# Early-fusion block on eight cores: no idle products ahead of one group of transposes, down products over 128 rows, four half transfers of weights under way

## The chip, the cores and the metric

The kernel runs on the 8 cores of one Trainium2 chip. Each core computes two of the 16 batches from beginning to end; the cores exchange nothing, and each reads its own copy of all weights from HBM. The metric is the device time in microseconds of the slowest core. A core has TensorE (PE in the profile, PEld for its weight loads), VectorE (DVE), ScalarE (ACT), GpSimd (POOL) and SyncE (SP, which here issues the transfers).

## The reference, cut to what matters

An image is cut into patches, the real part of a 2-D FFT of each is projected to 192 numbers, a class token and 128 text tokens join, and there are 325 tokens for each batch. Attention with 12 heads and rotary positions follows, then a soft mixture of 64 experts with 16 slots each (`phi`). The part at the end of the kernel is this:

```
Xs  = einsum('bmd,bmnp->bnpd', x, D)              # 64 experts x 16 slots, d = 192
hdn = layernorm(Xs, ln_g, ln_b)
hdn = gelu(einsum('bnpd,ndh->bnph', hdn, w1) + b1)   # h = 384
Ys  = einsum('bnph,nhd->bnpd', hdn, w2) + b2
Y   = einsum('bsd,bms->bmd', Ys, C)
```

All is float32. `w1` and `w2` have 64 matrices of 192 x 384 and 384 x 192, 18.9 MB each; every core reads both whole, 37.7 MB.

## The kernel before, in words

**Three phases.** The patch phase builds the tokens; the attention phase runs its two batches one after the other (`period`, first with u = 0, b = 0 and then u = 1, b = 1), with work for the next batch laid between; the dispatch and expert phase forms slots, runs the experts and combines. Each engine has its program written out in order, and semaphores tie them: a PE wait on `max_ready` is a wait for VectorE's maxima.

**The second q transposes.** For softmax without overflow, VectorE takes the maxima of all scores and writes their negatives beside the queries (`put_maxima`, lines 1105 to 1111, which ends with `max_ready`). The queries with the maxima are then transposed again on PE: `q_T_again` (line 729) calls `stack_T` for six pairs of heads. Ahead of its wait for `max_ready`, the first `stack_T` issues WARM_AGAIN = 6 idle products (`keep_warm`, line 675), whose result nobody reads. ScalarE copies the transposes out (line 958), and then the scores follow. Just ahead in PE's order stand the values and the first queries of the other batch (lines 658 and 659). This happens once for each batch.

**Experts in pairs of groups.** The 64 experts are worked off in 8 steps (NPAIR), each with 8 experts: four places of 32 columns (GE, EC), and at each place two experts, one in the upper and one in the lower 64 rows. A step is: `up` (line 1505, 24 products for w1 into two PSUM banks after a product for the bias in each), gelu on ScalarE (line 1712, one for each bank), `turn` (line 1538, two halves of three transposes and a copy by VectorE to `hT`), `down` (line 1551), a copy by ScalarE and a predicated copy by VectorE, and `combine` (line 1571). PE issues up(i+1), turn(i, 0), a part of combine(i-1), turn(i, 1), the rest of combine(i-1), down(i). In `down`, w2 lies in its slot with the first expert of a place in rows 0 to 63 and the second in rows 64 to 127, six values of h to a row; so a product is 64 rows by 32 columns, and there are 6 x 4 x 2 = 48 of them for a step. Each float32 product is two records in the profile.

**Transfers of weights.** Each of the 32 loads (16 of w1, 16 of w2; `LOADS` gives their order) brings 4 experts into a slot in two halves (PARTS) of 128 rows of 4,608 bytes, 589,824 bytes each. w1 has 8 slots (RING1), w2 has 7 (RING2), most of them laid over space that earlier phases leave. SP issues all halves in order (`load`, line 1990): for a load it first waits until the slot is free (lines 1892 and 1899 in BESIDE_UP: until an up or a down has read it), and ahead of each half, until the half UNDER_WAY = 3 before it has landed (`part_landed`, line 2004). In the attention phase it is two (IN_ATTENTION). That a whole load is there SP tells PE by `landed`, when it has waited for the load's second half; PE waits for `landed` in `up_bias` and in `down`. Of the 32 loads, 8 are issued in the attention phase, 6 in the dispatch and 18 (BESIDE_UP, 36 halves) beside the experts.

Of the kernel before, what the change touches and what calls it, by code (L numbers as in the profile page):

```python
# [25 lines left out]
P = 128  # L26
D = 192
DB = D - P
# [18 lines left out]
HID = 2 * D  # L47
# [51 lines left out]
class Alloc:  # L99

    def __init__(self, nc, ctx, tag):
        self.nc, self.ctx, self.tag = nc, ctx, tag
# [434 lines left out]
def attention_phase(nc, attn, hb, h2, phis, phi_in, phiT, sq, pn, tokens, lg0, late_in, weights):  # L537
# [4 lines left out]
    with ExitStack() as ctx:  # L542
        a = Alloc(nc, ctx, "at")
        ident, identb, identr, mask, rope, wa, wb = (attn[n] for n in ATTN_TENSORS)
# [10 lines left out]
        half = a.sb("half", [P, SLOTS_PER])  # L555
# [16 lines left out]
        max_ready = a.sem("max_ready")  # L572
# [10 lines left out]
        block = ctx.enter_context(nc.Block())  # L583

        VN, SN = 70, 94
        WARM_FIRST, WARM_AGAIN = 10, 6
        WARM_PAIR, WARM_MIDDLE, WARM_LAST, WARM_SCORES, WARM_OUT = 1, 2, 3, 4, 3
        V_FIRST = 19
        V_ALONE = 15
# [45 lines left out]
        def _(pe):  # L635
# [36 lines left out]
            def keep_warm(o, n):  # L672

                for _ in range(n):
                    pe.matmul(o[:, 0:D], ident[:], wa[:, 0, :], start=True, stop=True)  # L675

            def stack_T(u, first, p, warm=0, sources=()):

                o = s.take()
                pe.wait_ge(s_freed, s.free())  # L680
                keep_warm(o, warm)
                for sem, n in sources:
                    pe.wait_ge(sem, n)
                for t in range(QT):
                    mm = pe.transpose(o[:, t * P:t * P + P].bitcast(F32R),  # L685
                                      stk[u][:, t, first + 2 * p:first + 2 * p + 2, :].bitcast(F32R), identr[:].bitcast(F32R))
                mm.then_inc(s_filled, 1)
# [40 lines left out]

            def q_T_again(b, u):

                stack_T(u, 0, 0, WARM_AGAIN, ((max_ready, b + 1),))
                for p in range(1, PAIRS):
                    stack_T(u, 0, p)
                at["q2"] = s.n
                assert s.n == S_AGAIN[b], (s.n, "again")
# [115 lines left out]
            def period(b, u, prepare=True, transpose=True):  # L851
# [6 lines left out]
                if prepare:  # L858
                    values(w, (2,))
                    queries_keys(w, 0)  # L860
                q_T_again(b, u)
                if prepare:
                    queries_keys(w, 1)
# [377 lines left out]
EC = B * SLOTS_PER  # L1241
# [3 lines left out]
def dispatch_expert_phase(nc, xsT, hb, phis, gb_in, ident, lg, e1T, xs0, e2s, weights, tokens, ident2, sel, b1f, b2f, b1s, b2s, swap,  # L1245
# [3 lines left out]
    with ExitStack() as ctx:  # L1249
        a = Alloc(nc, ctx, "di")  # L1250
# [3 lines left out]
        half = a.sb("half", [P, ST])  # L1254
# [23 lines left out]
        hbank, tbank, ybank, cbank = (mbank, sbank[2]), sbank[3], (sbank[0], sbank[1]), vbank  # L1278
# [4 lines left out]
        h_filled, h_used = a.sem("h_filled"), a.sem("h_used")  # L1283
# [54 lines left out]
        def halves_in(i):  # L1338

            return [j for j in (2 * i, 2 * i + 1)]  # L1340
# [61 lines left out]
        def _(pe):  # L1402
            keep_clock(pe, mbank, ident, 5)
            for k in range(2):
                for t in range(DT):
                    c0 = k * P + t * HALF
                    mm = pe.transpose(vbank[2][:, c0:c0 + HALF], gb_in[:, k, :, t:D:DT], ident[0:HALF, 0:HALF])  # L1407
# [92 lines left out]
            def bias(o, rows, q, n):  # L1500

                pe.matmul(o[:, 0:n], sel[q % SELS][:].bitcast(F32R),
                          rows[:].bitcast(F32R), start=True, stop=True, skip_group_check=True)
# [34 lines left out]
            def turn(i, half):  # L1538

                n = 2 * i + half  # L1540
                if half == 0:
                    pe.wait_ge(h_used, 2 * i + 2)
                if n == 0:
                    pe.wait_ge(s_freed, RING + SN - 2)
                if n >= 1:
                    pe.wait_ge(t_read, n)
                for t in range(DT):
                    mm = pe.transpose(tbank[:, t * P:t * P + P], hid[i % 2][:, :, DT * half + t:HID:HT2], ident[:])  # L1548
                mm.then_inc(t_filled, 1)

            def down(i):

                if i == 0:
                    pe.wait_ge(s_freed, RING + SN)
                if i >= 1:
                    pe.wait_ge(ys_ready, B * i)
                for k in range(2):
                    bias(ybank[k], b2s, 2 * i + k, D)
                pe.wait_ge(t_read, 2 * i + 2)
                pe.wait_ge(weights.landed, in_order(2, halves_in(i)))  # L1560
                for t in range(HT2):
                    for e in range(GE):
                        w = weights.w2s[(2 * i + e // 2) % RING2]
                        for k in range(2):
                            r = slice(DB * k, DB * k + DB)
                            mm = pe.matmul(ybank[k][EC * e:EC * e + EC, 0:D], hT[r, t, EC * e:EC * e + EC],  # L1566
                                           w[r, e % 2, D * t:D * t + D], start=False, stop=(t == HT2 - 1),
                                           skip_group_check=True)
                mm.then_inc(y_filled, 1)

            def combine(i, ts):
# [47 lines left out]
            for i in range(NPAIR):  # L1619
                if i + 1 < NPAIR:  # L1620
                    up(i + 1, (0, 1, 2))
                if i == 0:
                    slots_T(1, 1)
                turn(i, 0)
                if i >= 1:
                    combine(i - 1, (0,))
                turn(i, 1)
                if i >= 1:
                    combine(i - 1, (1, 2))
                down(i)  # L1630
# [287 lines left out]
GE = 4  # L1918
PAIR_E = 2 * GE
NPAIR = N_EXP // PAIR_E  # L1920
DT = 3
HT2 = 6
WROW = D * HID // DB
HALVES = 2 * NPAIR
RING1, RING2 = 8, 7
# [5 lines left out]
class Weights:  # L1931
# [4 lines left out]


    def __init__(self, nc, ctx, w1, w2):
        self.w1, self.w2 = (x.rearrange("n a b -> (n a b)").rearrange("(j e r f) -> j r e f", e=2, r=P, f=WROW)
                            for x in (w1, w2))  # L1940
        a = Alloc(nc, ctx, "wt")
        self.nc, self.started = nc, 0
        self.part_in = [a.sem(f"part_in{q}") for q in range(2 * PARTS)]
        self.landed = a.sem("landed")
        self.w1s, self.w2s = [], []
# [28 lines left out]
                           ident2[:, n:n + PAIR_E - 1:2].unsqueeze(2).to_broadcast([P, GE, EC]))  # L1974


PARTS, UNDER_WAY, IN_ATTENTION = 2, 3, 2
FIRST_LOADS = [(1, 0), (1, 1), (2, 0), (2, 1), (1, 2), (1, 3), (2, 2), (2, 3)]
IN_DISPATCH = [(k, j) for j in range(EARLY, EARLY + 3) for k in (1, 2)]
BESIDE_UP = [(1, 8), (1, 9), (1, 7), (1, 10), (2, 7), (2, 8), (1, 11), (2, 9), (1, 12), (1, 13), (2, 10), (2, 11),  # L1980
# [4 lines left out]
def in_order(k, js):  # L1985

    return max(LOADS.index((k, j)) for j in js) + 1


def load(eng, w, k, j, under_way):  # L1990

    assert LOADS[w.started // PARTS] == (k, j)
    dst, src = (w.w1s[j % RING1], w.w1[j]) if k == 1 else (w.w2s[j % RING2], w.w2[j])
    for q in range(PARTS):
        behind_landed(eng, w)
        part_landed(eng, w, w.started - under_way)
        eng.dma_start(dst[:, q, :], src[:, q, :]).then_inc(w.part_in[w.started % (2 * PARTS)], 16)
        w.started += 1


def part_landed(eng, w, n):

    if n >= 0:
        eng.wait_ge(w.part_in[n % (2 * PARTS)], 16 * (n // (2 * PARTS) + 1))


def behind_landed(eng, w):

    n = w.started - UNDER_WAY
    part_landed(eng, w, n)  # L2010
    if n >= 0 and n % PARTS == PARTS - 1:
        eng.sem_inc(w.landed, 1)  # L2012
# [9 lines left out]
def load_w1(eng, w, j, under_way=UNDER_WAY):  # L2022

    load(eng, w, 1, j, under_way)


def load_w2(eng, w, j, under_way=UNDER_WAY):

    load(eng, w, 2, j, under_way)


def fusion_kernel(nc, i, out):
# [3 lines left out]
    with ExitStack() as all_ctx:  # L2036
# [30 lines left out]
        with ExitStack() as ctx:  # L2067
# [19 lines left out]
            with ExitStack() as early:  # L2087
# [13 lines left out]
                        i[tok + "proj_b"], i[tok + "cls_token"], i[tok + "position_embeddings"], i["c_dft"], hb, h2,  # L2101
                        f["phi"], phi_in, attn, attn_in, pt_early)
            attention_phase(nc, attn, hb, h2, phis, phi_in, phiT, sq, pn, tokens, lg0, late_in, weights)

        phi_ctx.close()
# [47 lines left out]
```

## Time and profile before

| | |
|---|---|
| median of 3 runs | 284.75 us (282.58 to 285.04) |
| profiled execution | 285.47 us |
| its span, slowest core | 283.9 us |
| spans of the eight cores | 277.1 to 283.9 us |
| PE busy | 248.1 us (87%) |
| PEld busy | 188.1 us (66%) |
| DVE busy | 133.9 us (47%) |
| ACT busy | 101.7 us (36%) |
| POOL busy | 52.1 us (18%) |
| transferred | 42.76 MB |

The profiled execution's own time is 1.6 us longer than the span from its first to its last instruction. Busy times are averages over phases with different limits; which engine or transfer ends a stretch is read from the chain of waits and from windows of the trace. A float32 product shows as two records, and the ends of pipelined products are modelled. The transfers' share in a window is the mean busy share of the core's 16 DMA engines.

### The profile page before, as it was taken

The numbers are of one execution on the slowest core, as the hardware profiler recorded it, in microseconds if no ns is written. First come the engines' busy times: TensorE is split into PE (matmuls) and PEld (weight loads), VectorE is DVE, ScalarE is ACT, GpSimd is POOL, SyncE is SP. The second block draws the span as 40 slices with busy tenths as digits, with TensorE's granted clock in tenths as the row PEclk, the third lists the DMA queues.
The fourth block names the chain that finished last, engine by engine and source line by source line (L and its number), as shares of the span: only waits on it lengthen the run. The fifth ranks groups of instructions, "written<-read, shape, count | busy, mean of one in ns | idle before, by whom it ended". The sixth has DMA issues, their size and how long they took to land. (4 is left out here: it accounts for less than half of the span.)

```text
span 283.9 us, 7207 instructions; the slowest of 8 cores (277.1 to 283.9 us)
## 1 busy us (share of the span) xinstructions
PE 248.1 (87%) x2675; PEld 188.1 (66%) x2675; DVE 133.9 (47%) x345; ACT 101.7 (36%) x224; POOL 52.1 (18%) x95
## 2 busy tenths in 40 slices
PE   7998999999989889899899899988889998638663
PEld 2587976877757668555886798965666665424552
DVE  6337525677586675214584478785121211101113
ACT  2123057751565533752357576342111110101000
POOL 7011101000016861000060002236122330000000
PEclk9999999999999999999999999999999999987999
DMA  6686003000375502757000655579889798889812
GB/s 105 78 135 173 4 5 79 2 0 2 80 250 172 172 0 49 214 172 235 1 2 0 175 161 166 154 201 286 258 267 328 251 293 262 298 263 303 294 64 72
DMA packets 14739, 42.76 MB, mean 151 GB/s; under 512 B 1813, under 2 KB 6442, under 8 KB 14706
## 3 DMA queue, kind: packets, MB, share of 16 engines
q1 hardware_dynamic: 14076, 41.90, 50.2%
q10 hardware_dynamic: 630, 0.40, 0.7%
q8 instruction: 22, 0.36, 0.5%
q14 instruction: 11, 0.09, 0.1%
HBM read 41.80 MB, written 0.50 MB: 149 GB/s over the span
## 5 line engine op out<-in xcount | busy, mean ns | idle before, releaser
L1102 DVE TENSOR_REDUCE at_mx<-at_vbank 128x1 f32<-128x326 f32 (+2 forms) x44 | 22.4, 555 | 8.5 <-PE at_vbank L722 8.4
L1854 DVE COPY all_lg<-di_sbank 128x384 f32<-128x384 f32 x16 | 8.9, 557 | 29.4 <-PE di_sbank L1548 29.4
L1858 DVE COPY_PREDICATED ys<-all_second,di_sbank 128x192 f32<-128x192 int32 x16 | 5.1, 370 | 35.5 <-ACT ys L1720 35.5
L1720 ACT COPY ys<-di_sbank 128x192 f32<-128x192 f32 x16 | 4.3, 323 | 45.9 <-PE di_sbank L1566 45.9
L1582 PE MATMUL di_vbank<-ys,e2s 128*128 128x193 f32 (+1 forms) x96 | 18.3, 329 | 2.7 <-DVE ys L1858 2.7
L1582 PEld LDWEIGHTS di_vbank<-ys,e2s 128*128 128x128 f32 (+1 forms) x96 | 14.7, 177 | 3.7 <-issue 3.2
L1566 PE MATMUL di_sbank<-wt_w_slot,all_lg 64*32 64x192 f32 x480 | 13.0, 324 | 4.7 <-SPq L2012 4.0
L958 ACT CAST at_qT<-at_sbank 128x384 fp32r<-128x384 f32 x24 | 10.5, 493 | 17.1 <-PE at_sbank L685 17.1
L1712 ACT ACTIVATE hid<-di_mbank 128x384 f32<-128x384 f32 x8 | 3.9, 490 | 30.4 <-PE di_sbank L1518 30.4
L1566 PEld LDWEIGHTS di_sbank<-wt_w_slot,all_lg 64*32 64x32 f32 x480 | 10.3, 105 | 5.4 <-issue 5.1
L1548 PEld LDWEIGHTS di_sbank<-all_ident,hid 128*128 128x128 f32 x48 | 7.8, 229 | 8.3 <-issue 8.3
L685 PE MATMUL at_sbank<-attn_identr,attn_stk 128*128 128x128 f32 x108 | 12.6, 256 | 0.1
L384 PEld LDWEIGHTS pt_bank<-pt_wemb,pt_img 112*128 112x128 f32 (+1 forms) x64 | 12.3, 254 | 0.2
L384 PE MATMUL pt_bank<-pt_wemb,pt_img 112*128 112x192 f32 (+1 forms) x64 | 12.5, 353 | 0.0
L1548 PE MATMUL di_sbank<-all_ident,hid 128*128 128x128 f32 x48 | 10.4, 326 | 2.0 <-DVE all_lg L1854 2.0
L1783 DVE TENSOR_REDUCE di_nms<-di_sbank 128x1 f32<-128x325 f32 x16 | 7.9, 491 | 8.4 <-PE di_sbank L1431 8.3
L685 PEld LDWEIGHTS at_sbank<-attn_identr,attn_stk 128*128 128x128 f32 x108 | 10.5, 141 | 1.6 <-issue 1.0
L675 PE MATMUL at_sbank<-attn_wa,all_ident 128*128 128x192 f32 x58 | 11.0, 334 | 0.3 <-ACT at_qT L958 0.3
L1518 PE MATMUL di_mbank<-late,xsT 64*32 64x384 f32 x24 | 6.2, 653 | 5.3 <-SPq L2012 5.3
L1367 POOL TENSOR_TENSOR di_srstd<-di_svar,di_half 128x4 f32<-128x4 f32 x4 | 4.1, 1031 | 36.4 <-DVE di_svar L1800 36.4
L1654 ACT ACTIVATE late<-di_sbank,di_nms 128x325 f32<-128x325 f32 x16 | 8.4, 531 | 6.5 <-DVE e2s L1786 6.5
L722 PE MATMUL at_vbank<-at_kT,at_qT 48*128 48x326 f32 (+2 forms) x72 | 10.2, 344 | 0.0
(303 smaller groups left out, 629.8 us busy)
## 6 DMA issues: line engine op xcount, KB each, us to landing
wt_w_slot<-in_L_ffn_w_dram SPq DMA_DIRECT2D x36, 576.0 KB, 5.8
late<-in_L_ffn_w_dram SPq DMA_DIRECT2D x12, 576.0 KB, 5.9
after_phi<-in_L_ffn_w_dram SPq DMA_DIRECT2D x8, 576.0 KB, 6.4
all_lg<-in_L_ffn_w_dram SPq DMA_DIRECT2D x4, 576.0 KB, 6.1
w1last<-in_L_ffn_w_dram SPq DMA_DIRECT2D x4, 576.0 KB, 6.4
pt_img<-in_x_dram SPq DMA_DIRECT2D x6, 196.0 KB, 7.3
phi_in<-in_L_ffn_phi_dram SPq DMA_DIRECT2D x1, 768.0 KB, 6.9
pt_pw_a<-in_L_tok_proj_w_dram SPq DMA_DIRECT2D x1, 216.0 KB, 3.0
```

The costliest lines, as they stand in the source:

```text
L384: mm = pe.matmul(bank[u * 2 + t][0:r, 0:D], px, wemb[:, p, :], start=(p == 0), stop=(p == PWS - 1))
L675: pe.matmul(o[:, 0:D], ident[:], wa[:, 0, :], start=True, stop=True)
L685: mm = pe.transpose(o[:, t * P:t * P + P].bitcast(F32R), stk[u][:, t, first + 2 * p:first + 2 * p + 2, :].bitcast(F32R), identr[:].bitcast ...
L722: mm = pe.matmul(o[:, j * keys:(j + 1) * keys], qT[u][r:r + MROW, h // 2, t * P:t * P + P].bitcast(F32R), kT[u][r:r + MROW, h // 2, 0:keys ...
L958: act.copy(dst[:, p, :].bitcast(F32R), o[:, 0:LP].bitcast(F32R)).then_inc(s_freed, 1)
L1102: dve.tensor_reduce(mx[u][:, t, h0:h0 + 2 * n - 1:2], o[:, 0:n * keys].rearrange("p (n k) -> p n k", n=n), AX.X, ALU.max).then_inc(v_freed, 1)
L1548: mm = pe.transpose(tbank[:, t * P:t * P + P], hid[i % 2][:, :, DT * half + t:HID:HT2], ident[:])
L1566: mm = pe.matmul(ybank[k][EC * e:EC * e + EC, 0:D], hT[r, t, EC * e:EC * e + EC], w[r, e % 2, D * t:D * t + D], start=False, stop=(t == HT ...
L1582: mm = pe.matmul(cbank[t][0:r, b * (D + 1):(b + 1) * (D + 1)], e2s[b][:, i, t * P:t * P + r], ys[:, b, i % YS, :], start=(i == 0 and b == ...
L1654: act.activation(e1T[:, n, :], o[:, 0:L], ACT.Exp, bias=nms[u][:, n:n + 1]).then_inc(s_freed, 1)
L1783: dve.tensor_reduce(nms[u][:, n:n + 1], o[:, 0:L], AX.X, ALU.max, negate=True)
L1854: dve.tensor_copy(hT[:, DT * half:DT * half + DT, :], tbank[:, 0:HID].rearrange("p (t c) -> p t c", t=DT)).then_inc(t_read, 1)
```

## The change

Three edits. The idle products ahead of the second q transposes are given for each batch, none for the first and six for the second. UNDER_WAY goes from 3 to 4, so that a half is issued when the half four before it has landed; the count of semaphores for halves (four) stays. And w2 is laid out otherwise: each half of a load (two experts) is copied so that a row of a slot holds three values of h of the first expert and then three of the second, so that all 384 values of h of an expert fill 128 rows by three. A row thus arrives as two pieces of 2,304 bytes from two places in HBM. `down` then has products of 128 rows by 32 columns, 2 x 3 x 4 = 24 for a step, one bank after the other. `turn` transposes the hidden values of one expert of each place in each half, and its half 0 waits for the first gelu alone, half 1 for the second.

```diff
-        WARM_FIRST, WARM_AGAIN = 10, 6
+        WARM_FIRST, WARM_AGAIN = 10, (0, 6)
...
-                stack_T(u, 0, 0, WARM_AGAIN, ((max_ready, b + 1),))
+                stack_T(u, 0, 0, WARM_AGAIN[b], ((max_ready, b + 1),))
...
-                if half == 0:
-                    pe.wait_ge(h_used, 2 * i + 2)
+                pe.wait_ge(h_used, 2 * i + half + 1)
...
-                    mm = pe.transpose(tbank[:, t * P:t * P + P], hid[i % 2][:, :, DT * half + t:HID:HT2], ident[:])
+                    mm = pe.transpose(tbank[:, t * P:t * P + P], hid[i % 2][:, half, t:HID:DT], ident[:])
...
-                for t in range(HT2):
-                    for e in range(GE):
-                        w = weights.w2s[(2 * i + e // 2) % RING2]
-                        for k in range(2):
-                            r = slice(DB * k, DB * k + DB)
-                            mm = pe.matmul(ybank[k][EC * e:EC * e + EC, 0:D], hT[r, t, EC * e:EC * e + EC],
-                                           w[r, e % 2, D * t:D * t + D], start=False, stop=(t == HT2 - 1),
-                                           skip_group_check=True)
+                for k in range(2):
+                    for t in range(DT):
+                        for e in range(GE):
+                            w = weights.w2s[(2 * i + e // 2) % RING2]
+                            c = WROW // 2 * k + D * t
+                            mm = pe.matmul(ybank[k][EC * e:EC * e + EC, 0:D], hT[:, DT * k + t, EC * e:EC * e + EC],
+                                           w[:, e % 2, c:c + D], start=False, stop=(t == DT - 1), skip_group_check=True)
...
+        self.w2 = w2.rearrange("n a b -> (n a b)").rearrange("(j e k r f) -> j r e k f", e=2, k=2, r=P, f=WROW // 2)
...
-PARTS, UNDER_WAY, IN_ATTENTION = 2, 3, 2
+PARTS, UNDER_WAY, IN_ATTENTION = 2, 4, 2
...
-        eng.dma_start(dst[:, q, :], src[:, q, :]).then_inc(w.part_in[w.started % (2 * PARTS)], 16)
+        dst_q, src_q = dst[:, q, :], src[:, q]
+        if k == 2:
+            dst_q = dst_q.rearrange("r (k f) -> r k f", k=2)
+        eng.dma_start(dst_q, src_q).then_inc(w.part_in[w.started % (2 * PARTS)], 16)
```

## Rows read from the trace of the kernel before

**Rows 1.** First line of the page: span, and the range over the cores.
```profile
span 283.9 us, 7207 instructions; the slowest of 8 cores (277.1 to 283.9 us)
```

**Rows 2.** Chain that ended last, in time: start us, us, what.
```profile
181.30 3.96 PE di_sbank L1484 x24
185.49 4.84 DMA late<-in_L_ffn_w_dram
...
198.35 5.80 DMA wt_w_slot<-in_L_ffn_w_dram
...
266.62 6.37 DMA wt_w_slot<-in_L_ffn_w_dram
```

**Rows 3.** SP's own waits: line, on what, us in total, times, longest.
```profile
SPq L2004 <- DMA wt_w_slot<-in_L_ffn_w_dram: 54.7, 29, 4.1
...
SPq L1899 <- PE di_sbank L1518: 1.6, 1, 1.6
```

**Rows 4.** Windows: us, busy of PE, PEld, DVE, ACT, POOL; PEclk, DMA share, GB/s.
```profile
198.00:268.00 70.00, 56.05 (x1100) 38.96 (x1100) 11.60 (x27) 8.83 (x26) 10.44 (x23) 0.95 0.87 283
```

**Rows 5.** Timeline, first q_T_again: start us, us, engine, line, operation, [idle before].
```profile
70.34 0.22 DVE L1110 SCALAR_TENSOR_TENSOR attn_stk<-at_mx,attn_stk 128x36 fp32r<-128x36 f32 x1
70.49 2.11 PE L675 MATMUL at_sbank<-attn_wa,all_ident 128*128 128x192 f32 x12
...
72.31 2.03 PE L685 MATMUL at_sbank<-attn_identr,attn_stk 128*128 128x128 f32 x18
...
72.90 2.39 ACT L958 CAST at_qT<-at_sbank 128x384 fp32r<-128x384 f32 x6 [3.13 <-PE at_sbank L685]
...
75.81 0.56 DVE L1065 TENSOR_TENSOR at_rot<-at_vbank,attn_rope 128x384 f32<-128x384 f32 x1 [2.11 <-PE at_vbank L659]
```

**Rows 6.** Window around the first q_T_again, columns as in rows 4.
```profile
64.00:76.00 12.00, 12.00 (x80) 9.41 (x80) 8.07 (x19) 3.19 (x8) 0.63 (x2) 1.00 0.05 8
```

**Rows 7.** Half transfers of L1997: 70 to 140 us, then 190 to 270.
```profile
DMA to landing us min/median/max: 4.0/5.1/7.6
...
DMA to landing us min/median/max: 5.2/6.1/7.7
```

**Rows 8.** Windows of the transfers, columns as in rows 4.
```profile
159.50:163.50 4.00, 4.00 (x34) 3.97 (x33) 1.87 (x2) 2.84 (x7) 0.00 (x0) 1.00 0.98 287
187.00:193.00 6.00, 5.89 (x79) 4.37 (x80) 4.52 (x16) 2.04 (x4) 3.17 (x4) 1.00 0.98 273
...
210.00:220.00 10.00, 8.75 (x168) 5.74 (x161) 1.75 (x4) 1.42 (x4) 2.35 (x5) 1.00 0.94 319
250.00:260.00 10.00, 4.66 (x66) 1.58 (x50) 0.64 (x2) 0.54 (x2) 0.00 (x0) 0.66 0.93 314
```

**Rows 9.** Line L240, phi's issue on SP: ns min/median/max.
```profile
L240 SPq DMA_DIRECT2D phi_in<-in_L_ffn_phi_dram x1: 432/432/432, 22.0 to 22.0; - x1
```

**Rows 10.** Timeline of pairs in the expert loop, columns as in rows 5.
```profile
215.51 0.49 ACT L1712 ACTIVATE hid<-di_mbank 128x384 f32<-128x384 f32 x1 [3.98 <-PE di_sbank L1518]
...
223.61 0.67 PE L1548 MATMUL di_sbank<-all_ident,hid 128*128 128x128 f32 x3
...
229.29 0.44 PE L1502 MATMUL di_mbank<-all_b1s,sel 128*128 128x384 f32 x1
...
237.60 0.45 PE L1502 MATMUL di_mbank<-all_b1s,sel 128*128 128x384 f32 x1
```

**Rows 11.** Windows of the image and phi loads, columns as in rows 4.
```profile
4.00:12.00 8.00, 8.00 (x37) 3.41 (x35) 4.65 (x8) 2.23 (x5) 2.00 (x10) 1.00 0.82 106
25.00:27.00 2.00, 2.00 (x10) 2.00 (x10) 1.82 (x7) 1.59 (x1) 1.04 (x1) 1.00 0.76 253
```

**Rows 12.** Last down products and attended values (timeline); loads of L782 (by line).
```profile
273.20 2.18 PE L1566 MATMUL di_sbank<-wt_w_slot,all_lg 64*32 64x192 f32 x96 [1.34 <-SPq L2012]
...
85.78 1.21 PE L782 MATMUL at_vbank<-at_probs,attn_vaug 128*32 128x326 f32 x24
...
L782 PEld LDWEIGHTS at_vbank<-at_probs,attn_vaug x72: 106/110/110, 85.8 to 128.8; 128*32 128x32 f32 x72
```

More of the change, by code:

```diff
@@ L1938, in __init__ @@
     def __init__(self, nc, ctx, w1, w2):
-        self.w1, self.w2 = (x.rearrange("n a b -> (n a b)").rearrange("(j e r f) -> j r e f", e=2, r=P, f=WROW)
-                            for x in (w1, w2))
+        self.w1 = w1.rearrange("n a b -> (n a b)").rearrange("(j e r f) -> j r e f", e=2, r=P, f=WROW)
+        self.w2 = w2.rearrange("n a b -> (n a b)").rearrange("(j e k r f) -> j r e k f", e=2, k=2, r=P, f=WROW // 2)
         a = Alloc(nc, ctx, "wt")
```

## The prediction

> **What bounds the kernel now.** I began with the head of the page: the core shown needs 283.9 us from first to last instruction, the quickest of the eight 277.1 [rows 1]. So the metric is that of the unluckiest core. The profiled run took 285.47 us, 1.6 more than its span and 0.7 over the median of 284.75; the sum below is made against 285.47 and then set down by 0.7.
>
> Next the chain of waits, which says what ended last [rows 2]. Up to 185.26 us it is TensorE; from 185.49 it is one weight transfer after another, and only when the last has landed (266.62 + 6.37 = 272.99) come the last down products, the copies, the last combine and the store. From 198.35, where every link has the same form, to 272.99 there are 12 links, each the landing of one half transfer of the three under way, so 36 half transfers in 74.64 us: **2.07 us per half of 589,824 bytes**. The waits of SP say the same: it waits nearly always on a landing (L2004), and on up products (L1899) once, for 1.6 us [rows 3]; free slots do not hold it. Over 198 to 268 us the DMA engines are busy 0.87 of the time and move 283 GB/s, TensorE is busy 56 of 70 us [rows 4]. So the end is set by the pace of the transfers, and 13% of the DMA engines' time is empty.
>
> **The change, part by part.**
>
> *Six idle products out of the first batch.* At the first q_T_again the queries end, and TensorE starts twelve records of L675 (two for each product) at 70.49 and the first transposes at 72.31 [rows 5]. What the transposes need, the maxima, is written by VectorE's L1110 from 70.34 for 0.22 us, so it is there at 70.56. Without the products the transposes can start at 70.56 and some 0.1 for the signal: 72.31 - 70.66 = **1.65 us**. Does it reach the end? ScalarE had waited 3.13 us for these transposes, so it moves along. VectorE idles 2.11 us, from 73.70, until the next queries come (75.81); moved to 74.16 these still come after it is free. POOL and SP wait on those two. No load that arrives at a fixed time is waited for from here to 185 us, so I take the whole 1.65, and 0 as the poor end. The clock was at its upper level before, beside and behind them (1.00, that is 2.4 GHz [rows 6]); the engine did real products before 70.49 and goes straight on with transposes, so I price the clock at nothing and keep its loss for a rival.
>
> *Four halves under way.* A half's landing took 5.1 us in the median where two were under way (70 to 140 us) and 6.1 with three [rows 7]: 2.55 and 2.03 us per half. If the fourth again adds 1.0 us, it is 7.1 / 4 = 1.78, a gain of 36 x 0.29 = 10.4 us; that is the good end. Against it stand stretches where several halves had been issued together and the engines were never empty: at a share of 0.98 they moved only 287 and 273 GB/s [rows 8], the latter 2.16 us per half, a loss of 3.2; that is the poor end. Steady stretches at 0.94 and 0.93 moved 319 and 314 [rows 8]. I cannot tell which kind a queue of four will be, and take the mean of the four, 298 GB/s or 1.98 us: 36 x 0.094 = **3.4 us** gained. The message that a load has landed is given one half later in SP's program, behind the same slot wait; it then stands behind one more issue, 0.43 us if as long as that of phi [rows 9], which goes out some two us before it, so nothing. The four halves issued around 185 to 187 us change little: the next one still waits for the first up products. TensorE covers the faster pace: from the bias products of one step to those of the next took 8.31 us where nothing held it (229.29 to 237.60), against 8 x 2.07 = 16.6 us of transfers for the same step; with 237.60 as the start of the seventh step it could be at the last down products near 257, where they now start at 273.20 [rows 10].
>
> *w2 in pieces of 2,304 bytes.* Each w2 half has 256 pieces of half the length; 18 of the 36 halves are w2. No row shows this length. On the kind side stand the phi pieces of 768 bytes, 253 GB/s at a share of 0.76, so 333 at full share or 36.9 ns each [rows 11]; the weight rows cost 4,608 x 16 / (283 / 0.87) = 227 ns. On the straight line between them two pieces of 2,304 cost 226: nothing. On the hard side stands 4 to 12 us, mostly image rows of 896 bytes: 106 GB/s at 0.82, 111 ns each; on the line from there two cost 310, 83 more, and eight such rows on each engine at the present share are 0.76 us per w2 half, 13.7 in all. The phi transfer is nearer in kind (128 partitions, one queue in order), so I take **0.4 us**, 3% of the hard end. Issuing phi's 1,024 pieces held SP 0.43 us; SP has two us for a half.
>
> *Down products over 128 rows.* 24 products instead of 48, so 48 records of 96. Before, eight tiles of 64x32 worked side by side, twelve records after one another on each: 2.18 us [rows 12]. After, four tiles of 128x32 have again twelve each. The attended values (L782) have that shape: 24 records, on each of four tiles 2 x (326 + 198 + 70) columns, in 1.21 us. At that rate 12 x 192 columns take 2.35 us, at the old one 2.18; only the last group's are on the path, the rest stand beside transfers. I take 0, ends 0 and +0.2. The Trainium skill (TensorE: Matmul & The Clock Gate, Part 3, What overlaps and what doesn't) says that weight loads run beside products only when their row groups differ; four tiles of 128 rows share all row groups, so by it each of twelve rounds would show a load of 110 ns and the sum be 1.3 us worse. The 24 records of L782, with loads of that length, in 1.21 us speak against that rule.
>
> *Turns by expert half.* Half 0 waits for one gelu instead of two, half 1 has a wait of its own for the second, ahead of the rest of the combine and the down products. The gelus of a step lie 7 us ahead of its first transposes (215.51 and 223.61 [rows 10]), so neither wait holds: nothing.
>
> **Sum:** -1.65 - 3.4 + 0.4 + 0 = -4.65. The profiled 285.47 becomes 280.8, the median 284.75 becomes **280.1**.
>
> **Rivals.** *The queue was full enough.* The stretches at 0.98 speak for it, the step from two to three and the 13% empty against it. Then only the idle products count: 284.75 - 1.65 + 0.4 = 283.5.
>
> *Every piece has its own price* (the side of slower). If a piece pays as image rows do, at each w2 transfer between 190 and 273 us, and the fourth half fills nothing, it is 284.75 - 1.65 + 13.7 = 296.8. It is slower than before once the mean pace passes 2.07 + 1.65 / 36 = 2.12 us per half, and by over 1% from 2.20. The phi rows speak against it.
>
> *The engines fill up.* At full share and the rate of the best stretch, 319 / 0.94 = 339 GB/s, a half takes 1.74 us: 36 x 0.33 = 11.9 gained, 271.6. The Trainium skill (HBM Reference, Specifications) gives about 358 GB/s for each core while both of a pair stream; by that a half takes 1.65 us and the time would be near 268, where TensorE's own work would begin to bind. No stretch here reaches it.
>
> *The clock falls.* If TensorE drops to 1.2 GHz behind 70 us, it costs about half of a low stretch: the only one shown, a mean of 0.66 over 250 to 260 us, where TensorE was busy 4.66 of 10 us [rows 8], is 6.8 us long, so 3.4 lost. The forecast becomes 283.5. Against it: no such pause arises at 70 us.
>
> **How the numbers follow.** About 1% (2.85 us) is what a measurement of this kernel can tell from no change: under 281.9 or over 287.6. Forecast 0.57, with its own range of 277 to 283 from half to one and a half of the DMA term and the ends of the small ones; full queue 0.23; priced pieces 0.09; filled engines 0.06; clock 0.05. Below 281.9 lie 0.54 of the forecast's and the filled engines: 0.60. Above 287.6 lie the priced pieces and a bit of the poor end of the queue: 0.10. The rest is 0.30. The range from 276.0 to 285.2 leaves out the filled engines, the priced pieces and about 0.05 beside them.
>
> **What would show it.** No L675 record at the first q_T_again and transposes near 70.66; the load behind them 1.65 us earlier; the chain from 185 us still made of transfers, each link some 7.9 us and four halves long, a share above 0.92 and near 298 GB/s in the steady stretch; landings near 7.9 us; last down products of 2.2 to 2.35 us; start of the last down products near 268.5 on the slowest core. Wrong would be: a share above 0.95 at 283 GB/s or less (full queue), a lower rate over w2 halves than over w1 (priced pieces), waits of SP on up or down products in place of landings, or a granted clock under 1.00 between 70 and 80 us.

## The result, and the profile after

The changed kernel takes **275.89 us** in the median of 4 runs (275.21 to 276.70), against 284.89 for the kernel before beside it: a ratio of 0.971, with a 95% interval from 0.964 to 0.978, so on 284.75 some 8.2 us less (6.3 to 10.2). One of the four runs of the kernel before in that comparison was disturbed (300.71) and is left out of the ratio. The forecast was 280.1: the direction holds, the gain is 1.8 times the 4.65 us of the sum. 275.89 lies just under the low end of the range (276.0); 284.75 times the ratio, 276.5, lies just inside.

The head of the page, its row of TensorE and its queue of instructions (packets, MB, share); then the window that covers most of the transfers (columns as in rows 4):

```profile
span 275.2 us, 6423 instructions; the slowest of 8 cores (271.2 to 275.2 us)
...
PE 245.3 (89%) x2279; PEld 184.0 (67%) x2279; DVE 134.0 (49%) x345; ACT 101.9 (37%) x224; POOL 52.1 (19%) x95
...
q8 instruction: 19, 0.31, 0.5%
```

```profile
198.00:262.00 64.00, 54.42 (x761) 36.80 (x761) 11.99 (x28) 9.06 (x26) 9.92 (x22) 0.95 0.99 313
```

The DMA engines are no longer empty for 13% of the time: the share rose from 0.87 to 0.99, the rate from 283 to 313 GB/s [rows 4].

The first q_T_again, timeline as in rows 5:

```profile
70.60 0.22 DVE L1110 SCALAR_TENSOR_TENSOR attn_stk<-at_mx,attn_stk 128x36 fp32r<-128x36 f32 x1
...
70.96 1.95 PE L685 MATMUL at_sbank<-attn_identr,attn_stk 128*128 128x128 f32 x18
...
71.48 2.40 ACT L958 CAST at_qT<-at_sbank 128x384 fp32r<-128x384 f32 x6 [1.45 <-PE at_sbank L685]
...
74.38 0.56 DVE L1065 TENSOR_TENSOR at_rot<-at_vbank,attn_rope 128x384 f32<-128x384 f32 x1 [0.41 <-PE at_vbank L659]
```

The transposes start 0.14 us behind the maxima (70.82) where they had started 1.75 behind them [rows 5]; ScalarE waits 1.45 us in place of 3.13, VectorE 0.41 in place of 2.11.

The end of the chain of waits, as in rows 2:

```profile
185.65 9.77 DMA late<-in_L_ffn_w_dram
...
195.60 7.43 DMA wt_w_slot<-in_L_ffn_w_dram
...
250.00 7.88 DMA late<-in_L_ffn_w_dram
...
258.09 2.19 PE di_sbank L1565 x48
260.41 0.55 ACT ys L1718 x2
...
264.58 2.13 PE di_sbank L1565 x48
```

It is still a chain of landings, but now with links of four halves: 8 of them from 195.60 to 257.88, so 32 halves in 62.28 us, 1.95 us each on this core. Behind it the chain is TensorE's and its helpers' for 14 us, and then the store's: the landing at 257.88 releases the down products of the seventh step, and the last ones at 264.58 come behind TensorE's own work. On the slowest core of the kernel before a landing released the very last products [rows 2, 12], and so it did on four more; on cores 0, 2 and 5 they too came behind TensorE's own work.

### The profile page after: what moved, and what is told of

Read it like the earlier page. It is cut to its first block, busy times and chain, and to the rows that moved or that the text cites. A ratio compares the mean times of both kernels' runs of the same rounds, so it can differ in the third digit from the quotient of the medians.

```text
span 275.2 us, 6423 instructions; the slowest of 8 cores (271.2 to 275.2 us)
## 1 busy us (share of the span) xinstructions
PE 245.3 (89%) x2279; PEld 184.0 (67%) x2279; DVE 134.0 (49%) x345; ACT 101.9 (37%) x224; POOL 52.1 (19%) x95
## 4 chain that ended last, share of the span: by engine, by line
DMA 26%; PE 18%; DVE 2%; issue 2%; ACT 1%; SPq 1%; DVEq 0%; ACTq 0%
DMA wt_w_slot<-in_L_ffn_w_dram 11%; DMA late<-in_L_ffn_w_dram 6%; PE di_sbank L1484 6%; DMA after_phi<-in_L_ffn_w_dram 3%; PE di_sbank L530 3%; DMA w1last<-in_L_ffn_w_dram 3%; DMA all_lg<-in_L_ffn_w_dram 2%; PE di_sbank L1470 2%; PE di_sbank L1431 2%; PE di_sbank L1565 2%; PE di_mbank L1965 1%; PE di_vbank L1580 1%; DVE all_h L1867 1%; DVE ys L1856 0%; ACT ys L1718 0%
## 5 line engine op out<-in xcount | busy, mean ns | idle before, releaser
L1565 PE MATMUL di_sbank<-wt_w_slot,all_lg 128*32 128x192 f32 x240 | 14.4, 344 | 3.4 <-SPq L2013 2.7
L1565 PEld LDWEIGHTS di_sbank<-wt_w_slot,all_lg 128*32 128x32 f32 x240 | 9.8, 114 | 5.4 <-issue 3.7
L1547 PEld LDWEIGHTS di_sbank<-all_ident,hid 128*128 128x128 f32 x48 | 6.9, 201 | 8.1 <-issue 8.1
L1547 PE MATMUL di_sbank<-all_ident,hid 128*128 128x128 f32 x48 | 9.4, 305 | 2.1 <-DVE all_lg L1852 2.1
L722 PE MATMUL at_vbank<-at_kT,at_qT 48*128 48x326 f32 (+2 forms) x72 | 10.2, 344 | 0.0
L1348 POOL TENSOR_TENSOR di_xr<-xsT 128x192 f32<-128x192 f32 x14 | 7.3, 542 | 13.8 <-PE di_sbank L1518 10.3
L675 PE MATMUL at_sbank<-attn_wa,all_ident 128*128 128x192 f32 x46 | 8.9, 336 | 0.3 <-ACT at_qT L958 0.3
```

The lines of the kernel that those rows point to most:

```text
L722: mm = pe.matmul(o[:, j * keys:(j + 1) * keys], qT[u][r:r + MROW, h // 2, t * P:t * P + P].bitcast(F32R), kT[u][r:r + MROW, h // 2, 0:keys ...
L1547: mm = pe.transpose(tbank[:, t * P:t * P + P], hid[i % 2][:, half, t:HID:DT], ident[:])
L1565: mm = pe.matmul(ybank[k][EC * e:EC * e + EC, 0:D], hT[:, DT * k + t, EC * e:EC * e + EC], w[:, e % 2, c:c + D], start=False, stop=(t == D ...
```

## The experiments

Eleven kernels. A time is the median of 6 to 12 executions (two in experiments 8 and 9); a ratio is to the kernel before on the same chip, with its 95% interval, and a gain in us is that ratio taken on 284.75. The **theory** at the start was that the fourth half alone brought what the sum missed; the **rival** that the new w2 layout, with its turns and products, did.

**1. The idle products alone.**

```diff
 kernel before
-        WARM_FIRST, WARM_AGAIN = 10, 6
+        WARM_FIRST, WARM_AGAIN = 10, (0, 6)
```

> Only the six idle products of the first batch are gone; three halves under way and the old down products stay. Theory (the fourth half brought what the sum missed, about 7 us in place of 3.4): the idle products are worth 1.65 us, so some 283.2 against 284.9 for the kernel before (ratio 0.994), and TensorE's transposes start near the maxima. Rival (the idle products are worth more, as every later load moves with them): 280 to 281 (ratio 0.983 to 0.986).

Measured: 282.3 us, ratio 0.9955 [0.9928, 0.9982], 1.3 us. The transposes start at 70.95, 0.14 behind the maxima. So the products are worth what was priced, or a bit less by the end.

**2. The fourth half alone.**

```diff
 kernel before
-PARTS, UNDER_WAY, IN_ATTENTION = 2, 3, 2
+PARTS, UNDER_WAY, IN_ATTENTION = 2, 4, 2
```

> Only the fourth half under way is added; idle products, w2 pieces of 4,608 bytes, turns and down products are as before. Theory: 36 halves at about 1.90 us in place of 2.07 to 2.10, a gain near 7 us, so 277 to 279 (ratio 0.973 to 0.98). Rival (the fourth half is worth the 3.4 us of the sum, and the new w2 layout with its turns and down products brings the rest): 281 to 282 (ratio 0.986 to 0.99). Rival (the queue was full enough): 284 to 285.5.

Measured: 280.82 us, ratio 0.9912 [0.9883, 0.9942], 2.5 us: the theory's 7 us are not there, and by the time alone it looks as if the fourth half were worth little. The windows from 200 to 250 us say otherwise. This is the slowest core's, at 318 GB/s; the mean of the eight is 326, where the kernel before has 292 and the changed one 317:

```profile
200.00:250.00 50.00, 42.47 (x794) 27.70 (x778) 7.65 (x18) 6.20 (x18) 9.93 (x22) 0.91 0.99 318
```

A half takes 589,824 / 326 = 1.81 us in place of 2.02, so 36 of them gain 7.6 us. Where did 5 of them go? The chain of waits of this run no longer holds one landing behind 200 us. It is TensorE all the way, with pieces called "issue" among it, time in which the engine waited for nothing that the profile shows:

```profile
209.14 2.11 PE di_sbank L1566 x96
212.60 4.11 issue
216.71 0.80 PE di_sbank L1518
...
237.93 0.79 issue
...
244.49 2.17 issue
246.66 0.65 PE di_mbank L1518
...
268.90 2.19 PE di_sbank L1566 x96
```

TensorE's waits from 205 to 262 us, the same run (line, on what, us in total, times, longest):

```profile
PE di_sbank L1518 <- issue: 4.1, 1, 4.1
PE di_mbank L1518 <- issue: 2.2, 1, 2.2
PE di_vbank L1582 <- issue: 0.8, 1, 0.8
PE di_sbank L1548 <- DVE all_lg L1854: 0.8, 5, 0.2
```

TensorE waits for no weights at all. It stops three times, 7.1 us, in the middle of a group of products whose first ones had just run, and its last down products start at 268.90, 8 us behind the end of the last weight transfer (260.83). What arrives in the stop at 212.60? The queues in its first 1.8 us and in the rest of it:

```profile
q1 hardware_dynamic: 137, 0.56, 96.3%
```

```profile
q1 hardware_dynamic: 190, 0.78, 99.6%
q8 instruction: 1, 0.02, 2.5%
```

A packet of the queue "instruction" lies in the stop, among 327 packets of weights. The new **theory**: TensorE's program is brought in by blocks through the same DMA engines, and a block that stands behind weight transfers comes too late. The page of the kernel before has this, against the rows of the changed one above:

```profile
PE 248.1 (87%) x2675; PEld 188.1 (66%) x2675; DVE 133.9 (47%) x345; ACT 101.7 (36%) x224; POOL 52.1 (18%) x95
...
q8 instruction: 22, 0.36, 0.5%
```

q8 shows 22 packets in 0.36 MB before, 16 KB each, and 19 after the change, which has 2 x (2675 - 2279) = 792 fewer instructions on TensorE. The Trainium skill (Runtime: NRT & Kernel Launch, Instruction fetch mechanics) says blocks of 16 KiB with 256 instructions, which agrees (792 / 256 = 3.1); that crossing a block's end is mostly hidden does not agree with the 4.11 us here. A stop also costs more than its length, for the clock falls behind it: products of L1518 take 0.48 us at 212.12 and 0.84 at 217.30, and the granted clock from 210 to 220 us is 0.83 in the mean.

All traces together tie the stops to these packets. From 190 us on, the kernel before and experiments 1, 2, 5, 7 and 8, the ones with 96 records of down products for a step, show 137 stops of 0.35 us or more over all their cores (two of them in experiment 8). Every one ends 0.9 to 1.6 us, in the median 1.4, behind the end of a packet of the instruction queue, also where that packet had ended before the stop began. In the changed kernel and experiments 3, 4, 6, 9, 10 and 11, with 48 records, no core shows one. A packet itself takes about 1 us whether the DMA engines are full or nearly empty (median 0.95 us in this run, 1.15 in experiment 8, from 208 to 256 us), so it is its start that comes late.

The stops are not new with the fourth half. In the kernel before, with three under way and a share of 0.86 to 0.92, TensorE stops as well, on all eight cores, 1.1 to 5.1 us in all on each. TensorE's waits from 205 to 262 us, its slowest core and then core 1:

```profile
PE di_sbank L1518 <- issue: 1.1, 1, 1.1
```

```profile
PE di_sbank L1518 <- issue: 3.6, 1, 3.6
PE di_mbank L1518 <- issue: 1.1, 1, 1.1
```

There the weights hide them: the last weight transfer ends only 0.6 to 1.2 us before the last down products start. In experiment 1 the stops sum to 0.4 to 8.1 us on a core, and on the one with 8.1, its slowest, they already set the end: its last weights are there 4.0 us early, those of the others 0.6 to 0.7. In experiment 2, with four halves, the weights are there 4.7 to 8.0 us early on every core, and what was hidden is paid.

**3. Three under way in the changed kernel.**

```diff
 kernel after
-PARTS, UNDER_WAY, IN_ATTENTION = 2, 4, 2
+PARTS, UNDER_WAY, IN_ATTENTION = 2, 3, 2
```

> The changed kernel with three halves under way in place of four; no idle products, the new w2 pieces, turns and down products stay. Theory (fourth half about 7 us, layout nothing): 282 to 284 (ratio 0.991 to 0.997), the same as without idle products alone. Rival (the layout brings some 3.5 us): 279 to 280.5 (ratio 0.98 to 0.985). Rival (pieces of 2,304 bytes cost something that the fourth half hides): above 285.

Measured: 281.75 us, ratio 0.9941 [0.9915, 0.9967], 1.7 us, as the theory had it. With three under way the new layout brings 0.4 us over experiment 1, less than the intervals tell apart. With 48 records TensorE waits for landings (L2013) and on no core for "issue", but the transfers still end last (0.6 us before the last down products start, on every core), so little comes of it:

```profile
PE di_mbank L1518 <- SPq L2013: 5.3, 2, 3.0
PE di_sbank L1565 <- SPq L2013: 3.2, 1, 3.2
```

**4. The idle products put back.**

```diff
 kernel after
-        WARM_FIRST, WARM_AGAIN = 10, (0, 6)
+        WARM_FIRST, WARM_AGAIN = 10, (6, 6)
```

> The changed kernel with the six idle products of the first batch put back; four halves under way and the new w2 layout stay. Theory: 1.65 us above the changed kernel's 275.9, so 277.5 (ratio 0.974 to the kernel before). Rival (the idle products are worth more): 279 to 281 (ratio 0.98 to 0.986).

Measured: 276.69 us, ratio 0.9768 [0.9734, 0.9802], 6.6 us. Experiment 2 and this one differ in the w2 layout, the turns and the down products alone, and by 4.1 us. So an edit that is worth nothing that can be told from noise with three halves under way is worth 4 us with four, when the transfers no longer cover the stops.

**5 and 6. The down products taken out of it, and alone.** The first has the old `down` in the changed kernel, the second the new `down` in the kernel before with four under way; pieces and turns stay as they were there. (This expectation and the later ones count records, two to a product: 96 and 48 for a step.)

```diff
 5: kernel after; 6: kernel before, UNDER_WAY = 4, the other way round
-                for k in range(2):
-                    for t in range(DT):
-                        for e in range(GE):
...
-                            mm = pe.matmul(ybank[k][EC * e:EC * e + EC, 0:D], hT[:, DT * k + t, EC * e:EC * e + EC],
-                                           w[:, e % 2, c:c + D], start=False, stop=(t == DT - 1), skip_group_check=True)
+                for t in range(HT2):
+                    for e in range(GE):
...
+                            mm = pe.matmul(ybank[k][EC * e:EC * e + EC, 0:D], hT[r, t, EC * e:EC * e + EC],
+                                           w[r, e % 2, D * t:D * t + D], start=False, stop=(t == HT2 - 1),
+                                           skip_group_check=True)
```

> The changed kernel with the old 96 down products over 64 rows put back; no idle products, four under way, the new w2 pieces and the new turns stay (the old products meet the new layout, so the output is not the reference's; only the time is read). Theory (TensorE's longer program stops for blocks of its own instructions while four halves fill the DMA engines): it stops in the middle of groups again, 1 to 4 us at a time near 212 and 242 us, the last down products start some 5 us behind the last landing, and the time is 278.5 to 280.5 (ratio 0.982 to 0.987 to the kernel before). Rival (the new w2 pieces or the turns bring the gain): as the changed kernel, 275.5 to 277 (ratio 0.969 to 0.973). On both, landings keep a pace of 1.80 to 1.90 us per half.

> The kernel before with four halves under way and only the 48 down products over 128 rows; idle products, w2 pieces of 4,608 bytes and the old turns stay (the new products meet the old layout, so the output is not the reference's; only the time is read). Theory (fewer TensorE instructions, so no stop for them): as the changed kernel with its idle products back, 276 to 277.5 (ratio 0.973 to 0.98), no idle time inside a group of up products. Rival (pieces and turns bring it): as with the fourth half alone, 280 to 281.5 (ratio 0.988 to 0.993).

Measured: with the old products 283.26 us (executions from 279.21 to 287.12), ratio 0.989 [0.9816, 0.9964]; with the new ones alone 276.46 us, ratio 0.9734 [0.9695, 0.9772]. The first lies above the 278.5 to 280.5 that were expected: on its slowest core the stops sum to 8.6 us and the last down products start 11 us behind the last landing, not 5. So pieces and turns bring nothing that shows, and the down products all of it. TensorE's waits from 205 to 262 us, experiment 5 and then 6:

```profile
PE di_mbank L1518 <- issue: 4.6, 2, 2.7
PE di_sbank L1565 <- issue: 4.0, 2, 2.2
```

```profile
PE di_mbank L1518 <- SPq L2011: 3.0, 1, 3.0
PE di_sbank L1566 <- SPq L2011: 2.7, 2, 1.7
```

**7. The same count of instructions in the new shape.** Is it the products over 64 rows that are slow, or their number? Here each product over 128 rows is split into two of 96 columns, so that a step has 96 records again.

```diff
 kernel after
-                            mm = pe.matmul(ybank[k][EC * e:EC * e + EC, 0:D], hT[:, DT * k + t, EC * e:EC * e + EC],
-                                           w[:, e % 2, c:c + D], start=False, stop=(t == DT - 1), skip_group_check=True)
+                            for d in (0, D // 2):
+                                mm = pe.matmul(ybank[k][EC * e:EC * e + EC, d:d + D // 2],
+                                               hT[:, DT * k + t, EC * e:EC * e + EC],
+                                               w[:, e % 2, c + d:c + d + D // 2], start=False, stop=(t == DT - 1),
+                                               skip_group_check=True)
```

> The changed kernel with each of the 48 down products over 128 rows split into two of 96 columns: the same shape of rows and the same columns in all, but 96 products and 96 weight loads again for each step, as many as the kernel before had. Theory (the number of TensorE instructions is what costs, through the blocks in which they are brought in): idle stretches of 1 to 4 us inside groups come back and the time is 278.5 to 283 (ratio 0.982 to 0.998). Rival (products over 64 rows are what was slow): 275.5 to 277.5 (ratio 0.97 to 0.977).

Measured: 282.84 us, ratio 0.9944 [0.9906, 0.9982]. The whole gain of the fourth half is gone, with 2663 records of products and 22 packets of instructions again. Its chain of waits:

```profile
216.64 1.86 PE di_sbank L1566 x80
218.50 3.06 issue
221.56 0.89 PE di_sbank L1566 x15
```

A group of down products stops after 80 of 95 shown records, with weights, inputs and banks all there, and goes on 3.06 us later. So the shape is not what costs; it is the number of instructions, or the pace at which a group uses them up, which the split doubles with it.

**8 and 9. Nearly empty DMA engines.** From the tile (1, 10) on each load brings 512 bytes of a row (of the first piece alone for the new w2 layout); the steps' work is unchanged.

```diff
 8: kernel before, UNDER_WAY = 4 (9: the like in the kernel after)
+THIN = 128
...
-        eng.dma_start(dst[:, q, :], src[:, q, :]).then_inc(w.part_in[w.started % (2 * PARTS)], 16)
+        n = THIN if w.started >= PARTS * LOADS.index((1, 10)) else WROW
+        eng.dma_start(dst[:, q, 0:n], src[:, q, 0:n]).then_inc(w.part_in[w.started % (2 * PARTS)], 16)
```

> The kernel before with four halves under way, but from the tile (1, 10) on each load brings 128 elements of a row in place of 1,152 to 1,152 x 4 bytes wide pieces (most weights stay those of earlier tiles, so the output is not the reference's; the steps' work on all engines is the same). This shows TensorE's steps beside nearly empty DMA engines. Theory (a block of instructions comes late because it stands behind weight transfers): no idle time over 0.7 us inside a group of products behind 205 us, end near 252 to 258. Rival (TensorE uses instructions up faster than blocks come even then): idle stretches of 1 us and more stay at the same instructions, end above 258.

> The same thin loads from the tile (1, 10) on in the changed kernel (the output is not the reference's; only the time is read): TensorE's steps with 48 down products. Theory (late blocks come from the transfers): within 2.5 us of the old down products with thin loads, of which 1.65 are the idle products. Rival (blocks come late by themselves): 5 us or more below it.

Measured: 271.22 us with the old down products, 267.96 with the new. The end that was expected for the first, 252 to 258 us, was at least 13 us too low: TensorE's steps alone take longer than I had thought. By its time the rival would have come true, but the stops, which the two differ in, say otherwise. TensorE's waits from 205 to 256 us with the old products, and the queue of instructions over the whole run:

```profile
PE di_vbank L1582 <- DVE ys L1858: 1.0, 1, 1.0
PE di_sbank L1548 <- DVE all_lg L1854: 0.9, 6, 0.2
```

```profile
q8 instruction: 22, 0.36, 0.6%
```

As many blocks and no stop, though TensorE is busy 49.15 of the 50 us from 200 to 250. Of the other seven cores two show a single stop each, 0.4 us and 0.9 us, both near 206.5, where the last whole halves have just landed (share from 202 to 207 us 0.90 and 0.81); behind it no core stops, at a share of some 0.3. So a block comes late where it meets weight transfers. The two runs differ by 3.3 us, of which 1.65 are the idle products; the prices of the expectation (2.5, or 5 and more) leave it between, nearer the theory. The last down products, old and new:

```profile
258.76 2.20 PE di_sbank L1566 x96
```

```profile
255.75 2.13 PE di_sbank L1565 x48
```

This is TensorE's own floor: the new products alone would end 8 us below the changed kernel, the old ones 5 us below it.

**10. Six halves under way** (with eight semaphores for them).

```diff
 kernel after
-PARTS, UNDER_WAY, IN_ATTENTION = 2, 4, 2
+PARTS, UNDER_WAY, IN_ATTENTION, RINGP = 2, 6, 2, 8
```

> The changed kernel with six halves under way (eight semaphores in place of four for them). Theory: the share is already 0.96 to 1.0 with four, so the pace moves from 1.86 to 1.75 to 1.85 us at best and TensorE's tail comes up behind it: 273 to 276.5 (ratio 0.96 to 0.972). Rival (every further half again fills what three left, 0.19 us per half): below 271. Rival (a deeper queue makes instruction blocks wait longer, and TensorE stops again): above 278.

Measured: 275.65 us, ratio 0.9729 [0.9688, 0.977], the changed kernel's time. The eight cores move 324 GB/s in the mean from 200 to 250 us against 317, at a share of 1.00, and behind the landing at 248.96 TensorE and its helpers hold the chain:

```profile
237.89 11.07 DMA w1last<-in_L_ffn_w_dram
249.16 0.82 PE di_mbank L1518
...
263.38 2.13 PE di_sbank L1565 x48
```

With four the engines are full; more only makes a landing longer (10.8 us in the median from 190 to 270 us, 7.5 with four).

**11. No idle products in the second batch either.**

```diff
 kernel after
-        WARM_FIRST, WARM_AGAIN = 10, (0, 6)
+        WARM_FIRST, WARM_AGAIN = 10, (0, 0)
```

> The changed kernel without the six idle products at the second batch's q transposes either. Theory (as in the first batch, transposes start about 1.6 us earlier, and the path to 185 us moves with them): 274 to 275 (ratio 0.962 to 0.967). Rival (something else is late there, or the granted clock falls behind the pause): 275.5 to 278 (ratio 0.97 to 0.976).

Measured: 276.0 us, ratio 0.9724 [0.9689, 0.9758]: nothing gained. In the second batch the idle products end where the maxima are ready; in the changed kernel they run from 104.93 to 107.15, VectorE's L1110 from 106.86 to 107.08, the transposes from 107.23. Without them TensorE stands still for 2.23 us, and then the clock is at its lower level (0.50, that is 1.2 GHz):

```profile
106.93 2.50 PE L685 MATMUL at_sbank<-attn_identr,attn_stk 128*128 128x128 f32 x18 [2.23 <-DVE attn_stk L1110]
```

```profile
107.00:110.00 3.00, 3.00 (x20) 2.88 (x21) 1.69 (x10) 2.38 (x6) 0.85 (x1) 0.50 0.00 0
```

That is the clock rival of the prediction, at the other batch. In the first one no such pause arises, and from 64 to 76 us the clock of the changed kernel is 1.00.

None of the nine kernels that bring all weights beats the changed kernel by more than the intervals tell.

## Why the prediction was right, and by how much it was wrong

**What bounds the kernel: right.** On the slowest core the end was set by the pace of the transfers, and the 13% of empty engine time was to be had. That TensorE, with its stops, already ended last on three of the other cores was not seen.

**Idle products, 1.65 us: right.** 1.75 - 0.14 = 1.61 us by the traces, 1.3 [0.5, 2.1] by experiment 1. The clock cost nothing there, as priced.

**Four halves, 3.4 us: the mis-sized term.** Over 200 to 250 us the mean core moves 317 GB/s in the changed kernel and 292 before, so 1.86 and 2.02 us per half: 36 x 0.16 = 5.8 us; the fourth half alone, with the old pieces, reads 326 GB/s and 7.6 us. The step that failed is "take the mean of the four, 298 GB/s". The stretches at 287 and 273 GB/s are windows of 4 and 6 us where several halves had just been issued together [rows 8], and 273 is the lowest of the eight cores (273 to 312); the steady ones, 319 and 314 GB/s at 0.94 and 0.93, were the kind to go by. The rule from the landings, 7.1 us for four, so 1.78 us per half, was much nearer. The slowest core of the profiled run before had the lowest rate of its eight (276 GB/s from 200 to 250 us, the others 287 to 305), and so had the slowest after (308, the others 314 to 321). That adds to the difference of this pair of runs.

**w2 pieces, 0.4 us: about right.** Means of eight cores from 200 to 250 us: 287 GB/s in experiment 3 against 292 in experiment 1, and 321 in experiment 4 against 326 in experiment 2. That is 0.03 us per half, some 1 us in all; the times of experiments 4 and 6 differ by 1.0, within their intervals. The priced pieces are out.

**Down products, 0 us: right for their duration, wrong for their effect.** The last 48 records take 2.13 us as the 96 had taken 2.18 [rows 12]: they stay at the old rate, and the rule that the prediction weighed against this, by which weight loads of full rows would show, is not borne out (48 loads of 110 ns in the median, 2.13 us in all). But duration was not what this edit changed. With four under way the old count of products costs 4.1 us (experiments 2 and 4), because TensorE stops for its own program.

**"TensorE covers the faster pace": wrong as it was argued.** It was said to reach the last down products near 257 us. With the old products and four under way it comes to them at 268.90; with the new ones at 264.58 on the slowest core, where transfers, not stops, had held it. Only with thin loads is it 255.75 to 258.76. The step of 8.31 us was one without a stop; the trace of the kernel before had the stops, on all eight cores, hidden behind the transfers. That TensorE covered in the end was the doing of an edit that I had put at zero.

**The sum.** Each edit alone gives 1.3 + 2.5 + 0.4 = 4.2 us (the 0.4 from experiments 1 and 3), near the forecast's 4.65; together they give 8.2. The nearness is luck: the 2.5 is 7.6 us of faster transfers less 5 us of stops, not the 3.4 that were worked out. That the range held is partly luck too: neither the larger gain of the transfers nor the stops were in it. The 4 us between are the pair of four halves and fewer instructions. A sum over edits had no place for it, and no rival held it.

**Open.** When a block is asked for, and behind how many transfers it stands, the traces don't show, nor whether it waits in the DMA engines or for HBM (thin loads relieve both): stops of one kernel at the same place range from 1.6 to 4.1 us over its cores (experiment 2, near 213 us).

## What to carry to other kernels

When a queue of transfers is made deeper, look at what else goes through the same engines: each engine's program does. Idle time called "issue" in the middle of a group of equal products, which ends some 1.4 us behind a packet of the instruction queue, was a stop for the program here; fewer and larger instructions cured it, at the same busy time. Look for such stops before the change, and on every core: what a slow transfer hides is paid when the transfer gets faster. And test edits in pairs: one that is worth nothing alone may be what lets another one pay.

## What had not been expected of the hardware

- TensorE's stops for its program, 0.4 to 4.4 us each, at shares of the DMA engines from 0.86 to 1.00, with three halves under way as with four (the longest in experiment 7, not on the core shown); and only two, of 0.4 and 0.9 us, on all eight cores with the same program and thin loads. Each ends 0.9 to 1.6 us behind the end of a packet of the instruction queue.
- Six transfers under way move as much as four: 324 GB/s in the mean of the eight cores against 317 to 326, at shares of 0.99 to 1.00; no core passed 332 GB/s from 200 to 250 us (experiment 6).
- After a stop of 2.23 us of TensorE the granted clock was 0.50 for the next 3 us; the products after the stop of 4.11 us took 0.84 us in place of 0.48.
